# Gathering the weighted-value matmuls of an attention row into four places of the schedule instead of seven

### What is the reference?

```python
h = tok_embedding(x)                                    # (32, 512, 64)
def attn(x):                                            # x = layernorm(h)
    q, k, v = x @ Wq, x @ Wk, x @ Wv                    # 8 heads of 32
    wei = einsum('bhtd,bhsd->bhts', q, k) * scale + slopes * rel
    wei = softmax(where(causal, wei, -inf), axis=-1)
    return einsum('bhts,bhsd->bhtd', wei, v) @ Wo + bo  # the product that is moved
h = h + attn(layernorm(h))
h = h + (einsum('bsi,oi->bso', layernorm(h), weight) + bias)
```

### Which lines change?

Jobs 2, 4 and 7, 6 change their places: 2 goes from segment 12 to 13, beside 3; 4 from 18 to 19, beside 5; 6 from 2 to 3 and 7 from 4 to 3, so that each segment that has a "mix" job has two of them. Number, shapes and operands of the matmuls stay; the lists of the other engines stay.

```diff
 PE_JOBS = [(-20, "x", 0), (-17, "qk", 0), (-17, "qk", 1), (-15, "qk", 2), (-10, "qk", 3), (11, "max", 0),
-           (13, "v", 0), (16, "v", 1), (21, "max", 1), (29, "mix", 0), (29, "mix", 1), (32, "mix", 2),
-           (33, "mix", 3), (38, "mix", 4), (39, "mix", 5), (42, "mix", 6), (44, "mix", 7), (47, "y", 0),
+           (13, "v", 0), (16, "v", 1), (21, "max", 1), (29, "mix", 0), (29, "mix", 1), (33, "mix", 2),
+           (33, "mix", 3), (39, "mix", 4), (39, "mix", 5), (43, "mix", 6), (43, "mix", 7), (47, "y", 0),
            (54, "ft", 0), (57, "fo", 0)]
```

### Where does the old version spend its time?

One profiled execution on the slowest core, in us unless ns is written; L12 is line 12 of the kernel. 1 busy time (PEld: TensorE's weight loads), 2 busy tenths in 40 slices (PEclk: granted clock), 3 DMA queues, 4 the chain that ended last, 5 costly groups with the idle time before them and its releaser, 6 DMA issues.

```text
span 953.3 us, 23717 instructions
## 1 busy us (share of the span) xinstructions
PE 876.0 (92%) x7495; PEld 625.3 (66%) x7495; DVE 755.7 (79%) x3072; ACT 698.6 (73%) x1540; POOL 694.1 (73%) x839
## 2 busy tenths in 40 slices
PE   3768999999999999999999999999999999999984
PEld 2656666666766666666676666666667676676653
DVE  4437888888888888888888888888888888888752
ACT  3334787777887887777788788777778878877663
POOL 7000887878878787787887878778787887778840
PEclk9875999999999999999999999999999999999987
DMA  5655455555556555555455655556555565555300
GB/s 165 249 112 134 110 122 118 135 129 129 118 119 141 134 124 117 118 137 135 113 125 122 141 128 129 118 117 140 135 116 117 127 141 126 121 121 123 74 7 12
DMA packets 84804, 116.76 MB, mean 122 GB/s; under 512 B 30852, under 2 KB 34500, under 8 KB 83908
## 3 DMA queue, kind: packets, MB, share of 16 engines
q1 hardware_dynamic: 84680, 115.25, 51.5%
HBM read 9.09 MB, written 4.26 MB: 14 GB/s over the span
## 4 chain that ended last, share of the span: by engine, by line
PE 76%; DVE 7%; ACT 7%; issue 6%; DMA 2%; SPq 2%; DVEq 0%; ACTq 0%
PE m_bank L895 18%; PE o_bank L930 16%; PE s_bank L913 15%; PE b_bank L996 6%; PE l_bank L943 6%; DVE unused L718 3%; PE a_bank L975 3%; PE b_bank L1015 3%; PE m_bank L876 2%; ACT inv_sum L578 2%; ACT log_sum L570 2%; ACT probs L530 2%; PE a_bank L964 2%; PE a_bank L965 2%; DVE nm_parts L729 1%
## 5 line engine op out<-in xcount | busy, mean ns | idle before, releaser
L718 DVE CUSTOM_DVE_ANT_0 unused<-m_bank,causal 128x512 bf16<-128x512 f32 (+3 forms) x1024 | 456.5, 484 | 97.4 <-PE m_bank L895 87.2
L530 ACT ACTIVATE probs<-s_bank 128x512 f32<-128x512 f32 x640 | 370.4, 597 | 87.0 <-PE s_bank L913 86.5
L456 POOL TENSOR_SCALAR_AFFINE_SELECT probs<-probs 128x640 f32<-128x640 f32 (+2 forms) x384 | 173.8, 485 | 205.2 <-ACT probs L530 204.9
L895 PE MATMUL m_bank<-stack 98*128 98x512 f32 (+3 forms) x1024 | 306.3, 361 | 15.2 <-DVE row_max L718 8.8
L913 PE MATMUL s_bank<-stack 100*128 100x512 f32 (+3 forms) x1024 | 273.3, 329 | 21.9 <-ACT probs L530 21.8
L895 PEld LDWEIGHTS m_bank<-stack 98*128 98x128 f32 x1024 | 177.1, 193 | 154.2 <-issue 101.3
L337 POOL TENSOR_TENSOR tail<-probs 128x768 f32<-128x768 f32 x124 | 227.6, 1836 | 10.3
L913 PEld LDWEIGHTS s_bank<-stack 100*128 100x128 f32 x1024 | 185.7, 192 | 45.4 <-issue 28.9
L930 PE MATMUL o_bank<-probs,values 128*32 128x512 f32 (+3 forms) x2048 | 190.7, 445 | 2.4 <-DVE mixed L761 2.4
L340 POOL TENSOR_TENSOR tail<-tail,probs 128x512 f32<-128x512 f32 x124 | 159.3, 1285 | 9.7
L343 POOL TENSOR_TENSOR tail<-tail,probs 128x256 f32<-128x256 f32 x124 | 90.9, 733 | 9.7
(11 more groups left out here) (104 smaller groups left out, 1112.7 us busy)
## 6 DMA issues: line engine op xcount, KB each, us to landing
stack<-nat SPq DMA_DIRECT2D x768, 128.0 KB, 2.3
stack<-codes_scratch SPq DMA_DIRECT2D x3, 2048.0 KB, 9.1
out_dram<-out_sb SPq DMA_DIRECT2D x32, 128.0 KB, 2.3
probs<-codes_scratch SPq DMA_DIRECT2D x4, 256.0 KB, 5.9
probs<-codes_scratch SPq DMA_DIRECT2D x1, 1024.0 KB, 10.8
stack<-nm_rows SPq DMA_DIRECT2D x64, 16.0 KB
probs<-in_L_attn_Wq_dram SPq DMA_DIRECT2D x2, 64.0 KB, 4.4
probs<-in_L_attn_Wk_dram SPq DMA_DIRECT2D x2, 64.0 KB, 3.9
```

The lines of the kernel that those rows point to most:

```text
L456: ins = pool.affine_select(out=part, in_=part, compare_op=ALU.is_ge, fill=0.0, base=0, pattern=[[0, width], [1, P]], channel_multiplier=-1)
L530: act.activation(probs[:, g, half, k, :], s_bank[idx % 2][:], ACT.Exp).then_inc(exp_done, 1)
L718: ins = dve.tensor_tensor_reduce(out=unused[:, r % 2, col:col + extent * P], in0=src[:, col:col + extent * P], in1=causal[:, SEQ - extent ...
L895: ins = pe.matmul(dst[:, col:col + extent * P], st[0:ALIBI_ROWS, 0, head, diag:diag + P], st[0:ALIBI_ROWS, 1, head, 0:extent * P], start=T ...
```

### How long did it take before?

| what | value |
|---|---|
| time, median of 3 runs | 955.86 us |
| profiled execution: time, span | 955.0 us, 953.3 us |
| busy share of TensorE, VectorE, ScalarE, GpSimd | 92%, 79%, 73%, 73% |
| mean granted TensorE clock | 0.966 of full speed |
| chain that ended last | TensorE 76%, VectorE 7%, ScalarE 7%, issue 6% |
| on that chain: maxima scores, values product, weight scores | 18%, 16%, 15% |
| TensorE idle before weight scores (behind ScalarE) | 21.9 us |
| TensorE idle before maxima scores (behind VectorE 8.8) | 15.2 us |

### What happened to the run time?

Run time stayed within half a per cent, up by 0.3%.

The kernel after takes 958.18 us (median of 11 runs, 956.28 to 959.04) against 955.02 us before (11 runs): the ratio is 1.003, with a 95% interval of 1.0017 to 1.0042. It is about 3 us slower, where 29 us less was forecast.

A forecast was written before the change was run, and what follows sets the result against it. The prediction took TensorE to bound the kernel (busy 92% of the span). Its terms, 19 + 20 - 10, gave some 29 us less: 926 us, range 911 to 943.

The forecast's parts named there:

- strongest way to a slower kernel: Longer bunches of products starve VectorE and ScalarE; each row loses 0.5 us more than it gains: 972 us, slower 0.06.
- 0.2 us for each return to the wide tiles: Score banks right after narrow-tile products: about 0.20 us per return, three fewer per row, 32 rows, about 19 us saved.
- the wait of 0.64 us for the exponential: TensorE's wait after a row's last sums for ScalarE's next exponential should all but vanish: 32 x 0.64 = 20 us.
- the give-back: Segment 3's bunch leaves VectorE without a bank, so its normalisation holds up the output projection: 0.3 us per row, 10 us lost.

### Why was the prediction wrong?

The main cause: the gathering does save TensorE time, but what it saves is spent waiting for VectorE and ScalarE. With the maxima cut to 64 columns per block and the exponentials to 128 of 512 columns, the four-segment schedule took 893.34 us against 916.96 us for seven segments, 23.6 us less; with the full work of those two engines it takes 958.18 us against 955.02 us. TensorE can be only two banks ahead of either engine. Spread over seven segments, the products gave VectorE and ScalarE time to empty banks; in four, they leave segments in which TensorE runs into that limit, and gathered segments in which the two engines get nothing. The prediction had this as its strongest way to a slower kernel, at 972 us with a chance of 0.06; it decided the outcome, at a smaller size.

The row, cut at the starts of banks of scores and of the output projection in TensorE's timelines (us; a representative row of each kernel; segments 0 to 7 of the next 20 count as 20 to 27, so jobs 6 and 7 leave 22 and 24; "relieved" are the two schedules with the shortened maxima and exponentials):

| stretch | before | after | relieved, seven | relieved, four |
|---|---|---|---|---|
| segment 12 to 14 (job 2 leaves 12) | 3.40 | 3.58 | 3.41 | 3.18 |
| 14 to 18 | 4.12 | 4.00 | 3.86 | 3.86 |
| 18 to 20 (job 4 leaves 18) | 3.36 | 3.47 | 3.36 | 3.07 |
| 20 to 22 | 1.99 | 1.56 | 1.56 | 1.58 |
| 22 to 25 (jobs 6, 7 into 23) | 4.35 | 4.81 | 4.33 | 4.38 |
| 25 to the projection | 2.87 | 2.85 | 2.55 | 2.22 |
| projection to 12 of the next row | 6.42 | 6.40 | 6.38 | 6.39 |
| sum | 26.51 | 26.67 | 25.45 | 24.68 |

Point by point:

- The prediction took 0.2 us for each return to the wide tiles and had three fewer per row, 19 us. The size was right, and rather low, for two of the three: 0.23 us (segments 12 to 14) and 0.29 us (18 to 20) in the relieved kernels. For the third none shows: from 22 to 25 the relieved kernels take 4.33 and 4.38 us, and in the second TensorE's loads still wait about 0.3 us a row for a result of VectorE (7.5 us between 200 and 850 us). The step that failed is that the saving lies on the path. With the other engines at full work the same two stretches got 0.18 and 0.11 us longer (0.12 us of the first come back from 14 to 18): behind the bare segment 12 TensorE waits for VectorE's maximum, behind the bare segment 18 for ScalarE's exponential.
- The Trainium skill, "TensorEngine Tiling (Array Packing)", section "Key Properties", states that a change of tiling mode drains TensorE. The relieved kernels agree, with 0.23 and 0.29 us for a change there and back.
- The prediction let the wait of 0.64 us for the exponential vanish, 20 us. It did: between 200 and 850 us TensorE's idle time for it fell from 16.1 to 0.4 us. But the row did not get shorter by it. TensorE now waits 0.40 us before the output projection, for VectorE's normalisation (10.1 us in that window, none before), and the wait had only moved.
- The prediction foresaw that VectorE would be the next to hold up the projection, and gave back 0.3 us per row for it. This is the term that was mis-sized. The stretch from segment 22 to the projection takes 7.66 us after and 7.22 before, 0.44 us more; by the prediction it should have become 0.54 us shorter (0.20 of a change of tiles and 0.64 of the wait, less 0.30). So, with the prediction's other two terms as they are, the give-back was about 1.3 us, not 0.3. Two things were left out: the bare segment 22, where TensorE waits for VectorE (0.37 us at the weights) and again before the projection of the next row's queries (0.32 us), and the order behind the bunch, in which VectorE, idle for 1.11 us, has two banks of maxima and a split to do before it normalises. Moved alone, jobs 6 and 7 made the kernel 6.1 us slower.
- What the prediction did not have at all is the one gain that stayed: with job 4 moved from segment 18 to 19, VectorE gets the last bank of its row 1.3 us earlier, and TensorE's wait for VectorE between segments 20 and 22 (0.43 us) goes. Alone this made the kernel 12.7 us faster, 940.89 us. What had made VectorE late there were two small instructions that took 0.50 and 0.65 us beside additions of GpSimd (the last section has the rows).
- Job 2, moved alone, made the kernel 4.7 us slower, 0.15 us per row. Only 0.04 us of it lie between segments 12 and 18; 0.11 us lie from 20 to 22, where the same two instructions of VectorE ended later in the row, again beside GpSimd's additions.

The three effects, each alone, add up to 1.9 us less (4.7 - 12.7 + 6.1), and the whole change took 3.2 us more; in time per row, 0.22 us of job 4's 0.45 us are lost when the others move too. In the change without job 2 segment 22 stands bare behind the shortened stretch and TensorE waits there again (26.49 us per row against 26.30 for the sum of the effects; from 22 to 25 it takes 4.79 us, and 4.61 with jobs 6 and 7 moved alone). That this bare segment takes the difference is read from the timelines and was not isolated by a run of its own. The relief took work from both engines at once, so the share of each is known only by which engine ended each wait; GpSimd's work was the same in all runs, so its part is not shown by a run.

### What carries over to other kernels?

A job placed between two producers' banks is also slack for the engines that empty them. Before gathering such jobs to save a change of mode, count for each segment left bare how long the consumers need for one bank (here 0.7 us and more on VectorE, against some 0.6 us of TensorE's two banks of scores), and follow the consumer's own list up to the next thing that the producer waits for: a wait that vanishes on one engine often stands again a few hundred nanoseconds later on another. Move one job at a time: here one of three moves was worth 1.1%, and the other two cost 0.6% each. And look at what makes a consumer late before a move is credited with the gain: here it was not the work on a bank but 1.15 us in two instructions that at their shortest take 0.14 and 0.17 us.

### What did the runs show of the hardware that was not expected?

The small VectorE instruction that negates the row maxima (128x16) has a median of 602 ns in the kernel after, with a least of 137 and a most of 1094 ns. The longest of the row shown, on VectorE and then GpSimd beside it:

```profile
515.66 1.05 DVE L729 TENSOR_SCALAR nm_parts<-row_max 128x16 fp32r<-128x16 f32 x1
```

```profile
515.40 1.28 POOL L340 TENSOR_TENSOR tail<-tail,probs 128x512 f32<-128x512 f32 x1
516.76 0.76 POOL L343 TENSOR_TENSOR tail<-tail,probs 128x256 f32<-128x256 f32 x1
```

It ends at 516.71, just behind GpSimd's addition (516.68). The Trainium skill, "SBUF — State Buffer", section "Who interferes with whom", states that VectorE's tensor_scalar can, in some of its modes, contend with GpSimd for a shared pair of ports, and that the one that comes second blocks until the other ends. This trace agrees with it; no run here took GpSimd's work away to show it.

In the kernel before, this instruction and the one behind it stood in the way of the bank of maxima that TensorE waited for at segment 22, on VectorE and then GpSimd beside it:

```profile
515.36 0.50 DVE L729 TENSOR_SCALAR nm_parts<-row_max 128x16 fp32r<-128x16 f32 x1
515.90 0.65 DVE L732 SCALAR_TENSOR_TENSOR nm_parts<-row_max,nm_parts 128x16 fp32r<-128x16 f32 x1
516.48 0.68 DVE L718 CUSTOM_DVE_ANT_0 unused<-m_bank,causal 128x512 bf16<-128x512 f32 x1
```

```profile
515.10 0.73 POOL L343 TENSOR_TENSOR tail<-tail,probs 128x256 f32<-128x256 f32 x1
515.80 0.73 POOL L467 TENSOR_TENSOR h_bo<-h_all,bo_bc 128x256 f32<-128x256 f32 x1
```

They end at 515.86 and 516.55, within 0.03 us of the ends of the two additions; their least times in this kernel are 144 and 174 ns. The time from segment 20 to 22 follows their end: in the row shown the second ends 1.32 us behind the start of segment 20 and the stretch takes 1.99 us; in the rows where it ends at 0.97 and 1.50 us, the stretch takes 1.63 and 2.17 us. With job 4 moved alone, the first still takes 0.91 us beside GpSimd, but both are done at 508.25, 0.68 us before VectorE can take up the bank of segment 20 (508.93). That GpSimd holds them up is read from the ends that fall together; the profile's spans on GpSimd are rough.
